# Spreading gate and mask rows over the partitions: transfers through memory in place of selecting matmuls

### What does this kernel compute?

```python
logits = xt @ gate_w.T                      # xt: 1024 tokens x 256
scores = softmax(logits, axis=-1)           # 8 experts
top_vals, idx = top_k(scores, 2)
weights = take_along_axis(scores, idx, axis=1)
xs = xt[:, None, :] * weights[:, :, None]
for e in range(8):
    mask = (idx == e)
    h = silu(einsum('tkd,hd->tkh', xs, w1[e]) + b1[e])
    x2 = einsum('tkh,dh->tkd', h, w2[e]) + b2[e]
    x3 = einsum('tkd,hd->tkh', xs, w3[e]) + b3[e]
    y = y + sum(x2 * x3 * mask[:, :, None], axis=1)
z = silu(xt @ sw1.T) * (xt @ sw2.T) @ sw3.T
out = x + y + z
```

### What does the change do?

The 8 rows of gates (32-bit) and of masks (16-bit) are stored to memory, and read back with each row broadcast to all 128 partitions, in three groups: expert 0, expert 1, experts 2 to 7. Gates and masks of a group are two transfers. The selecting matmuls, the copies of their results and the split of the gates in a high and a low part are gone. The transfers are issued by SyncE behind the loads of experts 0 and 1 and ahead of the load of expert 2. VectorE waits for a group's two transfers before the first use in experts 0, 1 and 2.

```diff
-    select = m.sb("select", [E, E, P], F16)
...
-    wT = [m.sb(f"gate_T{s}", [E, T], F16) for s in "hl"]
+    wT = m.sb("gate_T", [E, T])
...
-    W_BANK, M_BANK = (0, 1, 2), (3, 6, 7)
+    GROUPS = (slice(0, 1), slice(1, 2), slice(2, E))
...
     @block.sync
...
         load_expert(0, 0)
         load_expert(HID * D, 1)
+
+        sp.wait_ge(gT_out, 1)
+        sp.dma_start(scr["gate"], wT[:, :]).then_inc(rows_stored, 16)
+        sp.wait_ge(mT_out, 1)
+        sp.dma_start(scr["mask"], mT[:, :]).then_inc(rows_stored, 16)
+        sp.wait_ge(rows_stored, 32)
+        for g, es in enumerate(GROUPS):
+            for rows, to in ((scr["gate"], WB), (scr["mask"], MB)):
+                src = rows[es, :].rearrange("e t -> (e t)").rearrange("(o f) -> o f", o=1)
+                sp.dma_start(to[:, es, :].rearrange("p e t -> p (e t)"), src.broadcast_to([P, src.shape[1]])).then_inc(all_loaded[g], 16)
 
         for i in range(0, E // 2 - 1):
...
     @block.gpsimd
-        pool.memset(select[:, :, :], 0.0).then_inc(consts, 1)
+        pool.memset(before[:, :, :], 1.0).then_inc(consts, 1)
         pool.wait_ge(consts, 1)
-        pool.affine_select(out=select[:, :, :], in_=select[:, :, :], compare_op=ALU.not_equal, fill=1.0, base=0,
-                           pattern=[[-1, E], [0, P]], channel_multiplier=1).then_inc(consts, 1)
-        pool.wait_ge(consts, 2)
-        pool.memset(before[:, :, :], 1.0).then_inc(consts, 1)
...
     @block.tensor
             mm.then_inc(gT_ready, 1)
-        pe.wait_ge(gT_lo, 1)
+        pe.wait_ge(gT_out, 1)
         pe.wait_ge(mT_out, 1)
         pe.wait_ge(su_out, 2 * KS)
-        for job in range(NT2):
-            e, n = divmod(job, 2)
-            if job >= 3:
-                pe.wait_ge(wb_out, job - 2)
-                pe.wait_ge(mb_out, job - 2)
-            at = slice(n * HALF, (n + 1) * HALF)
-            wb, mb = W_BANK[job % 3], M_BANK[job % 3]
-            pe.matmul(bank[:, wb, :], select[:, e, :], wT[0][:, at], start=True, stop=False)
-            pe.matmul(bank[:, wb, :], select[:, e, :], wT[1][:, at], start=False, stop=True).then_inc(wb_ready, 1)
-            pe.matmul(bank[:, mb, :], select[:, e, :], mT[:, at], start=True, stop=True).then_inc(mb_ready, 1)
...
         pe.wait_ge(wf_loaded[0], 48)
         turn_weights(0, 0, (0, 1, 2))
-        pe.wait_ge(wb_out, NT2)
-        pe.wait_ge(mb_out, NT2)
         pe.wait_ge(we_lo, 3)
         first_two(0, 0, 0, 0)
...
     @block.scalar
         act.wait_ge(gT_ready, 1)
-        split_hi(act, wT[0][:, :], bank[0:E, 6:8, :].rearrange("p a b -> p (a b)"), SP).then_inc(gT_hi, 1)
+        act.activation(wT[:, :], bank[0:E, 6:8, :].rearrange("p a b -> p (a b)"), ACT.Copy, scale=1 / (SA * SW)).then_inc(gT_out, 1)
         act.wait_ge(gT_ready, 2)
-        act.activation(mT[:, :], bank[0:E, 4:6, :].rearrange("p a b -> p (a b)"), ACT.Copy).then_inc(mT_out, 1)
-        for job in range(NT2):
-            e, n = divmod(job, 2)
-            act.wait_ge(wb_ready, job + 1)
-            act.activation(WB[:, e, n * HALF:(n + 1) * HALF], bank[:, W_BANK[job % 3], :], ACT.Copy, scale=1 / (SP * SA * SW)).then_inc(wb_out, 1)
+        act.activation(mT[:, :], bank[0:E, 4:6, :].rearrange("p a b -> p (a b)"), ACT.Copy, scale=1 / (SA * SW)).then_inc(mT_out, 1)
...
     @block.vector
-        dve.wait_ge(gT_hi, 1)
-        split_lo(dve, wT[1][:, :], bank[0:E, 6:8, :].rearrange("p a b -> p (a b)"), wT[0][:, :], SP).then_inc(gT_lo, 1)
-        for job in range(NT2):
-            e, n = divmod(job, 2)
-            dve.wait_ge(mb_ready, job + 1)
-            dve.tensor_scalar(MB[:, e, n * HALF:(n + 1) * HALF], bank[:, M_BANK[job % 3], :], 1 / (SA * SW), None, ALU.mult).then_inc(mb_out, 1)
...
         def weigh(u, e, half, first):
 
             dve.wait_ge(a_ready, u + 1)
+            if half == 0 and e < len(GROUPS):
+                dve.wait_ge(all_loaded[e], 32)
             dve.tensor_tensor(ta[half][:, :, :], bank[:, 0:2, :], at_tokens(WB, e, half), ALU.mult).then_inc(ta_ready, 1)
...
+        "gate": nc.dram_tensor("gate_scratch", [8, T], F32).ap(),
+        "mask": nc.dram_tensor("mask_scratch", [8, T], F16).ap(),
```

More of the change, by code:

```diff
@@ L1644, in _, with experts @@
         next_norm.moments(dve)
-def experts(nc, m, a, x, norm, out, ident):
+def experts(nc, m, a, scr, x, norm, out, ident):
     E, HID, SHID = 8, 256, 512
@@ L1689, in experts @@
     wf_loaded = [m.sem(f"expert_loaded{i}") for i in range(2)]
-    consts = m.sem("select_before")
+    consts = m.sem("before_made")
     rows_turned, bias_out, gate_hi, gate_lo = m.sem("rows_turned"), m.sem("bias_out"), m.sem("gate_hi"), m.sem("gate_lo")
@@ L1694, in experts @@
     gstep = m.sem("gate_step")
-    gates_ready, gT_ready, gT_hi, gT_lo, mT_out = m.sem("gates_ready"), m.sem("gate_T_ready"), m.sem("gate_T_hi"), m.sem("gate_T_lo"), m.sem("mask_T_out")
-    wb_ready, mb_ready, wb_out, mb_out = m.sem("wb_ready"), m.sem("mb_ready"), m.sem("wb_out"), m.sem("mb_out")
+    gates_ready, gT_ready, gT_out, mT_out = m.sem("gates_ready"), m.sem("gate_T_ready"), m.sem("gate_T_out"), m.sem("mask_T_out")
+    rows_stored = m.sem("gate_rows_stored")
+    all_loaded = [m.sem(f"gates_of_all_loaded{i}") for i in range(3)]
     ws_turned, ws_hi, ws_lo = m.sem("shared_turned"), m.sem("shared_w_hi"), m.sem("shared_w_lo")
@@ L1708, in experts @@
     names = ("w1", "w3", "w2")
-    NT2 = 2 * E
-    W_BANK, M_BANK = (0, 1, 2), (3, 6, 7)
+    GROUPS = (slice(0, 1), slice(1, 2), slice(2, E))
     def units(eng, body):
@@ L1753, in _ @@
     def _(pool):
-        pool.memset(select[:, :, :], 0.0).then_inc(consts, 1)
+        pool.memset(before[:, :, :], 1.0).then_inc(consts, 1)
         pool.wait_ge(consts, 1)
-        pool.affine_select(out=select[:, :, :], in_=select[:, :, :], compare_op=ALU.not_equal, fill=1.0, base=0,
-                           pattern=[[-1, E], [0, P]], channel_multiplier=1).then_inc(consts, 1)
-        pool.wait_ge(consts, 2)
-        pool.memset(before[:, :, :], 1.0).then_inc(consts, 1)
-        pool.wait_ge(consts, 3)
         pool.affine_select(out=before[:, :, :], in_=before[:, :, :], compare_op=ALU.is_gt, fill=0.0, base=0,
                            pattern=[[1, E], [-1, E]], channel_multiplier=0).then_inc(consts, 1)
-        pool.wait_ge(consts, 4)
+        pool.wait_ge(consts, 2)
         pool.wait_ge(gstep, 6)
@@ L2139, in perceiver_layer @@
             phase(self_attention, a, x, late, norm_b, norm_c, ident, used)
-        phase(experts, a, x, norm_c, out, ident)
+        phase(experts, a, scr, x, norm_c, out, ident)
 def kernel(**inputs):
```

### What does the profiler show before the change?

How to read it: one execution, slowest core, us unless ns; L and a number is a source line. 1 busy time by engine, 2 the same in 40 slices (tenths; PEclk the granted TensorE clock), 3 DMA queues, 4 the chain that set the end, 5 groups by cost and what they waited for, 6 DMA issues and landing times. The chain is left out here.

```text
span 1676.4 us, 32982 instructions
## 1 busy us (share of the span) xinstructions
PE 1577.0 (94%) x13085; PEld 1113.0 (66%) x13085; DVE 1050.7 (63%) x2387; ACT 824.2 (49%) x1387; POOL 683.4 (41%) x614
## 2 busy tenths in 40 slices
PE   6967999999999999999999999999999679799997
PEld 3635777777777777777777777777777555544543
DVE  5644656566665656666565666656565658746886
ACT  6644555555555555555554555555544413344332
POOL 3205535444453535444453544445454418100222
PEclk9999999999999999999999999999999889897999
DMA  7895878788788979788887888878887200201110
GB/s 210 267 246 140 159 156 187 140 171 160 151 165 155 188 131 183 143 157 162 150 170 156 179 141 161 160 153 165 164 142 168 54 13 2 77 1 38 39 38 26
DMA packets 569115, 229.23 MB, mean 137 GB/s; under 512 B 516307, under 2 KB 555423, under 8 KB 566913
## 3 DMA queue, kind: packets, MB, share of 16 engines
q1 hardware_dynamic: 568961, 227.12, 65.8%
HBM read 68.63 MB, written 32.58 MB: 60 GB/s over the span
## 5 line engine op out<-in xcount | busy, mean ns | idle before, releaser
L848 POOL TENSOR_TENSOR prob_l<-prob,prob_h 128x768 f16<-128x768 f32 (+1 forms) x256 | 408.8, 1618 | 619.6 <-ACT prob_h L1058 619.5
L1126 DVE TENSOR_REDUCE maxes<-S 128x1 f32<-128x512 f32 (+1 forms) x384 | 261.6, 681 | 196.3 <-PE S L54 195.8
L1050 ACT ACTIVATE prob<-S,negmax 128x1508 f32<-128x1508 f32 x128 | 194.0, 1515 | 297.3 <-DVE negmax L1131 297.3
L52 PE MATMUL U_bank<-ctx_h,probT_h 128*128 128x256 f16 (+1 forms) x768 | 210.2, 274 | 0.2 <-DMA probT_l<-prob_l 0.2
L53 PE MATMUL U_bank<-ctx_l,probT_h 128*128 128x256 f16 (+1 forms) x768 | 209.9, 273 | 0.0
L54 PE MATMUL U_bank<-ctx_h,probT_l 128*128 128x256 f16 (+1 forms) x768 | 209.9, 273 | 0.0
L52 PE MATMUL U_bank<-front,probT_h 128*128 128x256 f16 (+1 forms) x768 | 209.5, 273 | 0.0
L54 PE MATMUL U_bank<-front,probT_l 128*128 128x256 f16 (+1 forms) x768 | 209.3, 273 | 0.0
L53 PE MATMUL U_bank<-front,probT_h 128*128 128x256 f16 (+1 forms) x768 | 209.2, 272 | 0.0
L1058 ACT ACTIVATE prob_h<-prob 128x768 f16<-128x768 f32 (+1 forms) x256 | 198.4, 829 | 0.3
L52 PE MATMUL S<-front 128*128 128x512 f16 (+2 forms) x512 | 160.6, 323 | 7.7 <-ACT prob L1050 5.7
(11 more groups left out here) (370 smaller groups left out, 3832.3 us busy)
## 6 DMA issues: line engine op xcount, KB each, us to landing
ctx_nat<-in_ctx SPq DMA_DIRECT2D x16, 1408.0 KB
skew_score_scratch<-rel_ext SPq DMA_DIRECT2D x32, 280.0 KB, 3.7
expert_f<-in_w SPq DMA_DIRECT2D x24, 256.0 KB, 3.2
kt_scratch<-KT SPq DMA_DIRECT2D x4, 1488.0 KB, 16.4
KT_b<-kt_scratch SPq DMA_DIRECT2D x16, 372.0 KB, 3.3
V_b<-v_scratch SPq DMA_DIRECT2D x16, 308.0 KB
rel_q<-skew_score_scratch SPq DMA_DIRECT2D x64, 77.0 KB, 2.5
skew_prob_scratch<-tprob SPq DMA_DIRECT2D x32, 154.0 KB, 2.5
```

Of the source, the lines that this page charges most:

```text
L52: pe.matmul(out, lh, rh, start=first, stop=False)
L848: pool.tensor_tensor(lo[:, c], prob[:, c], hi[:, c], ALU.subtract).then_inc(psplit_lo, 1)
L1050: act.activation(prob[:, :], S[:, :, :].rearrange("p n f -> p (n f)")[:, 0:AUD], ACT.Exp, bias=negmax[:, 0:1], scale=1 / (SA * SA), accum_ ...
L1126: dve.tensor_reduce(maxes[:, n:n + 1], S[:, n, 0:width(n)], X, ALU.max).then_inc(maxes_ready, 1)
```

### How long did it take before?

| | |
|---|---|
| median of 3 runs | 1683.38 us |
| profiled execution | 1678.15 us |
| its span | 1676.4 us |
| PE busy | 1577.0 us (94%) |
| DVE busy | 1050.7 us (63%) |
| ACT busy | 824.2 us (49%) |
| POOL busy | 683.4 us (41%) |
| data moved by DMA | 229.23 MB, 137 GB/s |
| granted TensorE clock, mean | 0.973 |

### What was expected?

TensorE's order of work was taken as the bound, with the DMA queue expected to cause no stall. About 17 us gained less perhaps 2 of small waits gave 1683.4 - 15 = 1668 us; predicted 1669, between 1662 and 1682.

### Did it help?

The kernel now needs 1.1% less time.

The kernel now takes 1664.68 us (median of 3 runs, 1662.25 to 1668.05); before it took 1683.38. The ratio is 0.9889 with a 95% interval of 0.9859 to 0.9918, so 18.7 us were gained, between 14 and 24.

A forecast was written before the change was run, and what follows sets the result against it.

The forecast's parts named there:

- 17.2 us earlier, the main term: On TensorE, without the 48 selecting matmuls, expert 0's weight transposes follow the gate and mask copies at once: 1521.26 - 1504.1 = 17.2 us.
- The clock behind the selecting matmuls: On TensorE, a stretch at half clock was expected to remain at about the same cost as before, only earlier.
- 2 us off for small waits: Perhaps 2 us of small waits were taken off the gain of about 17 us, leaving 15.
- The queue, the greatest doubt: DMA queue: 7.1 MB at about 316 GB/s lands near 1531, expert 2's weights wanted at 1534.2; no stall, margin 3 us.
- the rival: Broadcast reads at 200 GB/s: expert 2's weights near 1544, TensorE stalls 10 us, kernel 1677 us; no chance of its own given.
- First use of group one: Expert 0's gates and masks, the first group read back, land near 1511.5, before their first use near 1514.

### Why was the prediction right?

**The main cause.** The kernel is 18.7 us faster because 48 selecting matmuls stood in TensorE's order of work between the gate transposes and the first weight transposes of the experts, with nothing else to do there; this stretch shrank from 20.25 to 3.09 us. Put back alone, with nobody reading their results and gates and masks still coming by transfer, they brought the kernel back to 1681.9 us (1683.72 before on that chip, ratio 0.9993). The work of ScalarE and VectorE that vanished with them is no part of the gain.

**17.2 us earlier, the main term.** The forecast was that the weight transposes of expert 0 would follow the copies of the gates and masks at once. It was reckoned as the distance from the end of the mask copy to the first weight transpose in the trace before. Measured: 17.16 us. This held.

**A part of it is the clock.** With 48 matmuls of 128 rows put in the same place the granted clock stayed at 1.00 (2.4 GHz) and the stretch was 10.5 us longer than without them; with 8 rows it was at 0.50 (1.2 GHz) from 1.5 us on and the stretch was 19.2 us longer. So of the 17.16 us about 6.6 were the slow clock that these thin matmuls drew on themselves (17.16 - 10.52), the rest their plain time. The trace before agrees: 30 of the 48 took 0.43 us each in place of 0.22. The Trainium skill, "TensorE: Matmul & The Clock Gate", in the section on what's actually happening, says that the clock is set by how busy the engine has been. Here the engine was busy without a gap in both runs, and in one of them the clock stayed at 0.50 for all of 17.7 us, so being busy alone does not account for it. The runs differ in the rows (8 and 128) and in the values (mostly zeros, and dense ones); which of the two decides stays open.

**The clock behind the selecting matmuls.** The forecast expected a stretch at half clock of about the same cost as before. This step failed, by 2.4 us in the good direction. The transposes of expert 0's weights ran at 0.50 before and at 0.95 after, and the first unit's matmuls at 0.64 and 0.78: the time from the weight transposes of expert 0 to those of expert 1 went from 13.30 to 10.90 us. Most of this slow clock had been drawn by the selecting matmuls and left with them: put back with 8 rows they brought the transposes to 0.50 again and that time to 12.64 us, with 128 rows it was 1.00 and 10.96. A dip at the start of the first unit stayed in both kernels.

**2 us off for small waits.** The forecast took them off the gain. There were none in the stage; the middle, 123.17 us, is equal in both traces. The profiled execution lost 1.73 us at its end, where the clock fell within the last twelve matmuls (4.44 us in place of 2.75). From the last `tb` to the end it had 20.40 us; the kernel before and three of the four other kernels that were traced had 18.67 to 18.74, the fourth (all experts in one group) 19.8. What sets this was not tested. Together, 17.2 + 2.4 + 0.6 (ahead of the gate transposes) - 1.7 = 18.5 us, where the forecast had 17 - 2 = 15.

**The queue, the greatest doubt.** The forecast was that 7.1 MB at about 316 GB/s and 2 us of latency would be through 24 us after the reading starts, 3 us before TensorE wants expert 2's weights. It took 22.5 us from the issue of the first read to the landing of these weights (1513.11 to 1535.6), and 3.9 us were to spare. The rate was not one figure, though: from 1515.8 to 1519 the engines were at a share of 0.92 to 1.03 and moved only 108 to 197 GB/s, and from 1519 to 1529 381 to 470. So the fast part made up for a slow one, and the even 316 came out near the truth by that balance, which the forecast did not know of. What makes the start slow was not tested. Counted from the gate transposes, the weights landed 27.0 us after them (30 forecast), but TensorE also wanted them sooner, after 30.8 us (33.2 forecast), because the clock had given back 2.4 us; so little was added to the margin. With the transfers of experts 2 to 7 (4.7 MB) made twice, TensorE did wait 10.4 us for these weights and the kernel took 1675.62 us. So the rival was a real one: with broadcasts at 200 GB/s, which the forecast had weighed, much of the gain would have gone.

The Trainium skill, "DMA: Bandwidth & Descriptors", in the section on where 436 GB/s comes from, puts transfers between memory and SBUF at about 358 GB/s and the ports at 435, and names one measurement of 425 beside them. The trace has 470, 409, 430, 442 and 381 GB/s in the five windows of 2 us from 1519 to 1529, 426 in the mean. In this stretch these broadcasts were not held to the lower of the page's figures. The window with 470 shows a DMA share of 1.21, so single windows of 2 us are rough, and that figure is no sign of more than 435.

**First use of group one.** It was forecast that the first group would land 2.5 us before its use. It did land before it, but with 0.5 us to spare. The landing itself was near the forecast, 11.0 us after the gate transposes and not 10.5: the reading began 1.5 us sooner, and the two transfers took 6.5 us together in place of 4.5, with those of the other groups issued right behind (that they share the engines is a reading, not tested alone). The use came sooner, 11.4 us after the gate transposes and not 13, since the transposes and matmuls ahead of it ran at a higher clock. VectorE began on expert 0 at 1520.08, released by TensorE and not by a transfer. That rests on the three steps: with all experts in one group TensorE waited 7.7 us and the kernel took 1672.88 us.

### What carries over to other kernels?

When an engine goes through its program in order, ask what stands between two of its tasks that other work could do meanwhile: matmuls that only copy a row to all partitions can be had from a broadcasting transfer, if the engine has other work until the first part is wanted (here 8.9 us from the copied gates to the first group on all partitions, for 0.79 MB). Cut the transfer so that what is wanted first comes first, and count what is queued behind it: here the next weights had only about 4 us to spare. Thin matmuls (8 of 128 rows) cost as much as full ones by the column, and here they also drew the clock down for themselves and for the work after them, be it by their few rows or by their zeros.

### What did the runs show of the hardware?

- A run of 48 matmuls without gaps, with 8 rows of mostly zeros, brought the granted clock from 1.00 to 0.50 after 1.5 us in one trace and 4 in another; 48 matmuls of 128 rows with dense values in the same place kept it at 1.00 for all of 10.5 us.
- The 256 KB of masks of the first group, issued 0.4 us behind 512 KB of gates and with 5.5 MB issued behind them, took 6.1 us to land; the loads of 256 KB in this stage took a median of 3.2 before the change.
- Broadcast reads from memory into 128 partitions moved 381 to 470 GB/s in windows of 2 us from 1519 to 1529, but 108 and 197 in the 3.2 us before, at a DMA share just as high; the ordinary loads at the start of the stage moved 275 at a share of 0.87 (1453 to 1461 us, before the change).
- While they ran at a DMA share near 1.0, TensorE and VectorE kept their times: the middle of the stage took 123.17 us with and without them, and the `ta` product of VectorE 1.22 us with them and 1.21 to 1.23 without.
